# A weighted output projection moved one step later, into the banks of the scores, as three f16 products weighted by ScalarE

### What is the reference?

```python
# layer 0: x = x + tanh(g_xattn[0]) * attention(layernorm(x), ctx, ctx)      (16 heads of 8)
#          x = x + tanh(g_ffn[0]) * mixture(layernorm(x))                    (8 experts, top 2, capacity 1280)
# layer 1: x = x + tanh(g_xattn[1]) * banded_attention(layernorm(x), ctx, ctx)
#          x = x + tanh(g_ffn[1]) * _L1_ffn_ref(layernorm(x))
...
    def _L1_ffn_ref(hidden_states, sim_matrix, gates, q_proj, k_proj, v_proj, o_proj):
...
        HID, HD, E, MIN_E = (128, 128, 16, 2)
...
        b, t, c = hidden_states.shape
        rw = _gating(hidden_states, sim_matrix, gates).reshape(b, t, E)
        q = jnp.einsum('btc,ech,bte->bth', hidden_states, q_proj, rw)
        k = jnp.einsum('btc,ech,bte->bth', hidden_states, k_proj, rw)
        v = jnp.einsum('btc,ech,bte->bth', hidden_states, v_proj, rw)
        scale = 1.0 / math.sqrt(HD)
        scores = jnp.einsum('bqh,bkh->bqk', q, k) * scale
        if IS_CAUSAL:
            causal = jnp.tril(jnp.ones((t, t), dtype=bool))
            scores = jnp.where(causal[None], scores, -jnp.inf)
        attn = jax.nn.softmax(scores, axis=-1)
        ao = jnp.einsum('bqk,bkh->bqh', attn, v)
        out = jnp.einsum('bth,ehc,bte->btc', ao, o_proj, rw)
        return out
```

### What was edited?

- The product z of a tile is made one step later, between the banded attention's value products and the third part of `project`, into the four banks `psS`; it no longer uses `psR`, `psO` and `psP`.
- It is three f16 products (high by high, high by low, low by high) for each chunk in place of one f32 product. The output projections are split into `wo16` once, in `split_weights` of the first loop, and `aoT` is split into two f16 parts at each step, the high one by ScalarE and the low one by VectorE.
- `weight_outputs` moves from VectorE (four instructions of 128x512) to ScalarE (16 of 128x128 with a scale per row). `turn_shares` waits for it, chunk by chunk.
- The probabilities `pr` are turned as they are; the reciprocal of their sum goes into the weights `rwz` (128x16), with the scales of the f16 parts. `prn` is gone.
- The scaled copy of `qkv` moves from VectorE to the start of ScalarE's next step.
- The loops of SyncE, GpSimd, ScalarE and TensorE end one step later where they handle these results. The load of the output projections moves to the start of the program.

The diff, without most of its declarations:

```diff
 E_LAG = 3
-SUM_LAG = 5
+SUM_LAG = 6
 SPLIT_AT = 16
...
         w16 = sb("w16", [P, 2, E1, 3 * DM], F16)
-        widest = sb("widest", [P, 1])
-        exponent = sb("exponent", [P, 1], I32)
-        upscale = sb("upscale", [P, 1], I32)
-        upscale_f = sb("upscale_f", [P, 1])
+        widest = sb("widest", [P, 2])
+        exponent = sb("exponent", [P, 2], I32)
+        upscale = sb("upscale", [P, 2], I32)
+        upscale_f = sb("upscale_f", [P, 2])
+        ao_scale = sb("ao_scale", [P, 1])
+        z_scale = sb("z_scale", [P, 1])
         downscale = sb("downscale", [P, 1])
         wqkv = hres[:, T - 3 * E1:T, :].rearrange("p (e t) d -> p e t d", t=3)
-        wo1 = sb("wo1", [P, E1, DM])
+        wo32 = arena[:, 0:E1 * DM].rearrange("p (e d) -> p e d", e=E1)
+        wo16 = sb("wo16", [P, 2, E1, DM], F16)
         xs = part(0, E1, DM)
...
         prT = sb("prT", [P, P])
-        aoT = sb("aoT", [P, P])
+        aoT = sb("aoT", [P, 2, P], F16)
+        rwz = sb("rwz", [P, 2, E1])
+        turned_o = sc
         z = part(1, E1, DM)
...
         y_ps = psO[:, 272:400]
-        zb = (psR, psO, psP)
         lg_ps = psO[:, 400:400 + E1]
...
                 sp.dma_start(wqkv[:, :, e3, :], w.rearrange("e c h -> c e h")).then_inc(w32_in, 16)
+            sp.dma_start(wo32, o_proj.rearrange("e h c -> h e c")).then_inc(w32_in, 16)
             h_rows_d = h_rows.rearrange("(k j p) d -> k p j d", j=2, p=P)
...
                 store_h(slice(k, k + 1), hres[:, 2 * k:2 * k + 2, :])
-            sp.dma_start(wo1[:, :, :], o_proj.rearrange("e h c -> h e c")).then_inc(ewts, 16)
...
                     load_ctx2(k, off + 3)
-                if k is not None or 0 <= off - 6 < T:
-                    after(sp, res_s, number(k, off) - 5)
-                    sp.dma_start(tile(out_d, k, off - 6), result[:, (off - 6) % 2, :]).then_inc(res_out[(off - 6) % 2], 16)
-            run_steps(sp, -3, T + 5, -6, 3, step)
+                if k is not None or 0 <= off - 7 < T:
+                    after(sp, res_s, number(k, off) - 6)
+                    sp.dma_start(tile(out_d, k, off - 7), result[:, (off - 7) % 2, :]).then_inc(res_out[(off - 7) % 2], 16)
+            run_steps(sp, -3, T + 6, -7, 3, step)
             for s in res_out:
...
-                dve.wait_ge(w32_in, 48)
-                dve.tensor_reduce(widest[:, :], wqkv, AX.XYZ, ALU.max, apply_absolute_value=True)
-                dve.drain()
-                dve.tensor_copy(turned[:, :], widest[:, 0:1].broadcast_to([P, P])).then_inc(widths, 1)
+                dve.wait_ge(w32_in, 64)
+                dve.tensor_reduce(widest[:, 0:1], wqkv, AX.XYZ, ALU.max, apply_absolute_value=True)
+                dve.tensor_reduce(widest[:, 1:2], wo32, AX.XY, ALU.max, apply_absolute_value=True)
+                dve.drain()
+                dve.tensor_copy(turned[:, :], widest[:, 0:1].broadcast_to([P, P]))
+                dve.tensor_copy(turned_o[:, :], widest[:, 1:2].broadcast_to([P, P])).then_inc(widths, 1)
                 dve.wait_ge(widths_p, 1)
-                dve.tensor_reduce(widest[:, :], psR[:, 0:P], AX.X, ALU.max).then_inc(widths, 1)
+                dve.tensor_reduce(widest[:, :], psR[:, 0:2 * P].rearrange("p (w k) -> p w k", w=2), AX.X, ALU.max).then_inc(widths, 1)
                 dve.drain()
...
                 dve.tensor_scalar(upscale[:, :], exponent[:, :], -1.0, float((127 + 127 + 13) << 23), ALU.mult, ALU.add)
-                dve.tensor_scalar(downscale[:, :], exponent[:, :].bitcast(F32), 2.0 ** -13 / SHARE, None, ALU.mult)
-                dve.drain()
+                dve.tensor_scalar(downscale[:, :], exponent[:, 0:1].bitcast(F32), 2.0 ** -13 / SHARE, None, ALU.mult)
+                dve.tensor_scalar(z_scale[:, :], exponent[:, 0:1].bitcast(F32), tg[:, 3:4], 2.0 ** -13, ALU.mult, ALU.mult)
+                dve.drain()
+                dve.tensor_scalar(z_scale[:, :], z_scale[:, :], exponent[:, 1:2].bitcast(F32), None, ALU.mult)
+                dve.tensor_scalar(ao_scale[:, :], upscale[:, 0:1].bitcast(F32), 2.0 ** -13, None, ALU.mult)
                 dve.tensor_copy(upscale_f[:, :], upscale[:, :].bitcast(F32)).then_inc(scale_s, 1)
...
                 dve.scalar_tensor_tensor(w16[:, 1, :, :], w3, upscale_f[:, 0:1], w16[:, 0, :, :],
+                                         ALU.mult, ALU.subtract).then_inc(w16_s, 1)
+                dve.scalar_tensor_tensor(wo16[:, 1, :, :], wo32, upscale_f[:, 1:2], wo16[:, 0, :, :],
                                          ALU.mult, ALU.subtract).then_inc(w16_s, 1)
...
-            def weight_outputs(k, off, c):
-                i = number(k, off)
-                after(dve, z_p, i * 4 + c + 1)
-                if c == 0:
-                    after(dve, z_sum, i)
-                dve.scalar_tensor_tensor(z[:, 4 * c:4 * c + 4, :], zb[c % 3][:, :].rearrange("p (e d) -> p e d", e=4), tg[:, 3:4],
-                                         tile(rw, k, off)[:, 4 * c:4 * c + 4].unsqueeze(2).broadcast_to([P, 4, DM]),
-                                         ALU.mult, ALU.mult).then_inc(z_s, 1)
...
                 if has(-1 - E_LAG):
-                    after(dve, prT_p, m - 1)
-                    dve.tensor_scalar(prn[:, :], pr[:, :], screc[:, 0:1], None, ALU.mult).then_inc(pr_s, 1)
+                    after(dve, z_s, 4 * m - 8)
+                    dve.tensor_scalar(rwz[:, (off - 1 - E_LAG) % 2, :], tile(rw, k, off - 1 - E_LAG), screc[:, 0:1], z_scale[:, 0:1],
+                                      ALU.mult, ALU.mult).then_inc(rwz_s, 1)
                 if has(0):
...
                         keep_low_shares(m + 1, (off + 1 - E_LAG) % 2, c)
-                if has(-E_LAG):
-                    after(dve, qkv_p, m + 1)
-                    after(dve, ao_p, m - 1)
-                    after(dve, qkT_p, m)
-                    dve.tensor_scalar(qkv[:, (off - E_LAG) % 2, :], psP[:, 0:3 * DM], downscale[:, 0:1], None,
-                                      ALU.mult).then_inc(qkv_s, 1)
                 if has(1 - E_LAG):
...
                 if has(-1 - E_LAG):
-                    for c in range(4):
-                        weight_outputs(k, off - E_LAG - 1, c)
-                if not has(-1 - E_LAG):
-                    dve.drain()
-            run_steps(dve, -4, T + 4, -4, 4, step)
+                    after(dve, ao_s, m)
+                    dve.scalar_tensor_tensor(aoT[:, 1, :], psT[:, 0:P], ao_scale[:, 0:1], aoT[:, 0, :],
+                                             ALU.mult, ALU.subtract).then_inc(ao_lo, 1)
+                dve.drain()
+            run_steps(dve, -4, T + 4, -5, 4, step)
...
                 for e in range(0, E1, 4):
-                    w = act.activation(w16[:, 0, e:e + 4, :], wqkv[:, e:e + 4, :, :].rearrange("p e t d -> p e (t d)"),
+                    act.activation(w16[:, 0, e:e + 4, :], wqkv[:, e:e + 4, :, :].rearrange("p e t d -> p e (t d)"),
                                        ACT.Copy, scale=upscale_f[:, 0:1])
-                w.then_inc(w16_high, 1)
+                act.activation(wo16[:, 0, :, :], wo32, ACT.Copy, scale=upscale_f[:, 1:2]).then_inc(w16_high, 1)
...
+            def weight_outputs(k, off, c):
+                i = number(k, off)
+                after(act, z_p, i * 4 + c + 1)
+                if c == 0:
+                    after(act, rwz_s, i + 1)
+                    after(act, z_sum, i)
+                for e in range(4 * c, 4 * c + 4):
+                    w = act.activation(z[:, e, :], psS[:, c, (e % 4) * DM:(e % 4 + 1) * DM], ACT.Copy, scale=rwz[:, off % 2, e:e + 1])
+                w.then_inc(z_s, 1)
...
+                if has(-1 - E_LAG):
+                    after(act, qkv_p, m)
+                    after(act, ao_p, m - 2)
+                    act.activation(qkv[:, (off - 1 - E_LAG) % 2, :], psP[:, 0:3 * DM], ACT.Copy, scale=downscale[:, 0:1]).then_inc(qkv_s, 1)
                 if has(0):
...
                     after(act, sc_m, m)
-                    after(act, pr_s, m - 1)
+                    after(act, prT_p, m - 1)
+                    after(act, rwz_s, m - 1)
                     act.activation(pr[:, :], sc[:, :], ACT.Exp, bias=scmax[:, 0:1], accum_out=scsum[:, :]).then_inc(pr_e, 1)
+                if has(-2 - E_LAG):
+                    weight_outputs(k, off - 2 - E_LAG, 0)
                 if has(-1):
...
                     act.activation(gex[:, :], relu[:, :], ACT.Exp, bias=nomax[:, 0:1]).then_inc(g_ex, 1)
+                if has(-2 - E_LAG):
+                    for c in range(1, 4):
+                        weight_outputs(k, off - 2 - E_LAG, c)
                 if has(1 - E_LAG):
...
                     after(act, z_p, 4 * m - 4)
-                    act.copy(aoT[:, :], psT[:, 0:P]).then_inc(ao_s, 1)
+                    act.activation(aoT[:, 0, :], psT[:, 0:P], ACT.Copy, scale=ao_scale[:, 0:1]).then_inc(ao_s, 1)
                 if has(2):
...
-            run_steps(act, -4, T + 4, -4, 2, step)
+            run_steps(act, -4, T + 4, -5, 2, step)
...
```

(42 more changed lines are left out.)

### What did one profiled run look like?

One profiled execution on the slowest core, in us unless ns is written; L12 is line 12 of the kernel. 1 busy time (PEld: TensorE's weight loads), 2 busy tenths in 40 slices (PEclk: granted clock), 3 DMA queues, 4 the chain that ended last, 5 costly groups with the idle time before them and its releaser, 6 DMA issues.

```text
span 2137.9 us, 51836 instructions
## 1 busy us (share of the span) xinstructions
PE 1779.4 (83%) x15020; PEld 1325.0 (62%) x15020; DVE 1605.6 (75%) x4841; ACT 861.8 (40%) x2285; POOL 1015.3 (47%) x1504
## 2 busy tenths in 40 slices
PE   4969999920278866999999999999999999999997
PEld 3858888810167764666666666666666666666663
DVE  2777888858921116788888888888888888888874
ACT  2867888800033323333333333333333333333321
POOL 3323333310043335365665665665665665665554
PEclk9979999955589985999999999999999999999999
DMA  4000000010054631011011010110111011010000
GB/s 155 17 15 20 25 23 21 26 35 0 23 61 79 85 52 36 15 23 20 17 22 20 17 22 20 17 22 20 17 22 20 17 22 20 17 22 18 8 5 6
DMA packets 91182, 58.75 MB, mean 27 GB/s; under 512 B 16768, under 2 KB 82688, under 8 KB 91136
## 3 DMA queue, kind: packets, MB, share of 16 engines
q1 hardware_dynamic: 84480, 44.57, 7.2%
q0 software_dynamic: 6656, 13.64, 6.6%
HBM read 44.28 MB, written 13.89 MB: 27 GB/s over the span
## 4 chain that ended last, share of the span: by engine, by line
PE 54%; DVE 23%; issue 9%; DVEq 6%; DMA 3%; ACT 2%; POOL 1%; SPq 1%; POOLq 0%; ACTq 0%
PE psP L1584 13%; PE psO L1428 11%; PE psR L1420 7%; PE psS L1412 4%; DVE xsT L1083 4%; PE psR L1685 4%; PE psS L1547 3%; DVE arena L1093 2%; DMA rows_in<-h_rows,token 2%; ACT pT L1240 2%; DVE arena L925 2%; PE psR L1557 2%; PE psO L1557 1%; PE psP L1480 1%; PE psS L1606 1%
## 5 line engine op out<-in xcount | busy, mean ns | idle before, releaser
L1584 PE MATMUL psP<-w,xsT 128*128 128x384 f16 x3072 | 544.2, 327 | 1.8 <-issue 1.8
L1584 PEld LDWEIGHTS psP<-w,xsT 128*128 128x128 f16 x3072 | 295.3, 98 | 174.9 <-issue 6.1
L1240 ACT COPY pT<-psR 128x512 f32<-128x512 f32 x256 | 151.8, 593 | 460.1 <-PE psR L1420 460.1
L708 POOL TENSOR_TENSOR arena<-arena 128x512 f32<-128x512 f32 x192 | 249.6, 1300 | 91.9 <-DVE arena L1093 69.8
L1428 PE MATMUL psO<-vx,pT 128*64 128x18 f32 x4096 | 241.9, 215 | 1.5 <-ACT pT L1240 1.4
L1428 PEld LDWEIGHTS psO<-vx,pT 128*64 128x64 f32 x4096 | 229.1, 141 | 5.3 <-issue 1.5
L1685 PE MATMUL psR<-wo,aoT 128*128 128x512 f32 x256 | 142.4, 638 | 72.4 <-DVE arena L1093 39.0
L678 POOL TENSOR_TENSOR root<-veps,powr 128x3 f32<-128x3 f32 x70 | 62.0, 886 | 278.1 <-DVE veps L1174 277.9
L655 POOL DMA_INDIRECT rows_in<-h_rows,token x80 | 75.7, 946 | 246.8 <-DVE token L1042 144.6
L1420 PE MATMUL psR<-ident,es 128*128 128x128 f32 x1024 | 171.0, 292 | 19.4 <-ACT pT L1240 13.7
L772 DVE TENSOR_REDUCE mx<-psS 128x16 f32<-128x1024 f32 x128 | 156.5, 1223 | 19.3 <-PE psS L1412 12.7
(11 more groups left out here) (296 smaller groups left out, 3576.3 us busy)
## 6 DMA issues: line engine op xcount, KB each, us to landing
ctok<-in_ctx_dram SPq DMA_DIRECT2D x128, 64.0 KB, 1.8
vdup<-in_ctx_dram SPq DMA_DIRECT2D x128, 64.0 KB, 2.3
expert_rows<-rows_out SPq DMA_DIRECT2D x40, 128.0 KB, 2.0
h_rows<-hres SPq DMA_DIRECT2D x32, 128.0 KB, 1.8
arena<-in_L_ffn_W_dram SPq DMA_DIRECT2D x16, 256.0 KB, 4.2
out_dram<-result SPq DMA_DIRECT2D x64, 64.0 KB, 1.7
fetched<-expert_rows,fetch_row POOLq DMA_INDIRECT x128, 3.6
rows_in<-h_rows,token POOLq DMA_INDIRECT x80, 4.5
```

The lines of the kernel that those rows point to most:

```text
L708: pool.tensor_tensor(z[:, 0:4, :], z[:, 0:4, :], z[:, 4 * c:4 * c + 4, :], ALU.add).then_inc(z_half, 1)
L1240: act.copy(pT[:, b].rearrange("p g k -> p (g k)"), psR[:, :]).then_inc(pT_sb, 1)
L1584: w = pe.matmul(psP[:, 0:3 * DM], xsT[:, buffer, x_part, e, :], w16[:, w_part, e, :], start=(e == 0 and part == 0), stop=(e == E1 - 1 and ...
```

### How fast was the old version?

| what | before |
|---|---|
| median of 3 runs | 2127.72 us (2124.17 to 2130.78) |
| the profiled execution: time, span | 2139.8 us, 2137.9 us |
| granted TensorE clock, mean of the span; from 1080 to 2000 us | 0.928; 1.00 |
| busy over the span: TensorE, VectorE, ScalarE, GpSimd | 83%, 75%, 40%, 47% |
| busy in 1400 to 1600 us (200 us, the last loop): TensorE, VectorE, ScalarE, GpSimd | 187.0, 175.0, 73.4, 123.3 us |
| VectorE's weighting of one z chunk (L1093), mean | 743, 735, 735 ns (psR, psO, psP) |
| VectorE's low share of one chunk of inputs (L1083), mean | 676 ns |
| VectorE: `qkv` (L1216), `prn` (L1156), mean | 602, 286 ns |

### Did it help?

Run time went down by 3.3%.

The changed kernel takes 2059.01 us (median of 4 runs, 2056.75 to 2059.42) against 2128.65 us (median of 4 runs, 2124.17 to 2130.78): ratio 0.9666, 95% interval 0.9648 to 0.9683. It is 3.3% faster; the forecast was 2045 us.

What follows compares the result with a forecast made beforehand. The new ring through psS was taken to bound the gain in the last loop: 1.4 us a step times 64 = 90 us, less 11 us given back, from 2127.7 to 2049 us. It predicted 2045 us, range 1995 to 2095 us.

Steps and rivals of the forecast that it cites:

- the length of the step: Last loop: a step falls from 20.0 us to 18.4 to 19.5 us, taken as 18.6 us.
- Its sum: Whole kernel: 2127.7 us less 90 us in the last loop plus 11 us given back, 2049 us.
- Its rival: Last loop: ScalarE's weightings cost 0.4 us or more, step 20.3 us, about 2158 us; chance of slower 0.08.
- The ring through `psS`: Last loop: this new ring bounds the gain; next mask 9.3 to 10.4 us after the value products, 11.1 us before.
- `gex`: Last loop: ends 2.8 us after the value products; ScalarE may weight chunks 1 to 3 only behind it.
- the twelve weightings: Last loop, ScalarE behind `gex`: twelve activations at 0.27 to 0.36 us, 3.3 to 4.4 us.
- the rest of the step: Last loop, outside the stretch from value products to next mask: stays at 9.1 us.
- the gain of 64 steps: Last loop: 1.4 us gained a step, times 64, 90 us.
- the shorter products: Last loop, TensorE: 12 f16 products of 128x512 for z take an estimated 2.8 us, against 5.4 us including waiting.
- TensorE's own gain: Last loop: TensorE alone would gain about 2.5 us a step; the old z included 1.2 us of waiting.
- the ends: Given back: about 6 us for splitting output weights in the first loop, about 5 us for one more step at the end.

### Why was the prediction right?

The prediction said faster, 2045 us, with a range of 1995 to 2095 us; measured were 2059 us against 2129 us. The direction held, and the length of the step was forecast closely, in part because two misses in it offset each other. Its sum gave 2049 us; for the 2045 us it gave no reason. Its rival, that ScalarE's weightings cost 0.4 us or more each and make the step longer, did not come about: twelve of them followed each other every 0.27 us.

In this part z is the product of the attention output with the 16 output projections. The value products and, later in the same step, the band product are two blocks of TensorE in the banded attention (`psO<-vx,pT` and `psS<-band,ident_bf`); from one band product to the next is one step. The ring through `psS` is the chain of work that shares these four banks: z, ScalarE's weightings, the turned inputs, their low shares by VectorE, and the next band product.

**The main cause.** z left the end of the step, where it stood between VectorE's low shares and the next scores, and ScalarE took its weighting; the two only pay together. From the end of the value products to the next band product TensorE's stretch fell from 11.1 to 9.8 us, and the step in the middle of the loop from 20.01 to 18.72 us; the 63 steps of the last loop together give 78.5 us of the 80.2 us between the two profiled spans. (The medians are 70 us apart: the profiled execution of the kernel before was 11 us above its median, and where these lie is not shown.) With ScalarE's weighting alone, z left in its old place and banks, the kernel took 2128.9 us, a ratio of 0.9982 (0.9963 to 1.0001): the relief of VectorE alone gave nothing. With the new place and the weighting on VectorE it took 2257.7 us, a ratio of 1.0588; about 1.5 us of its step of 22.2 us were TensorE's lower clock, and by that estimate it would have been no faster than before without them either. With both, and z as f32 products as before, it took 2065.9 us, a ratio of 0.9694, nearly all of the gain. With the copy of `qkv` put back on VectorE it took 2058.7 us, so that copy is no part of the cause; the dropped `prn` (0.29 us of VectorE) was not tried alone. The old place costs because two chunks of z can only be made once VectorE has copied `qkv`, at the end of its longest chain of small instructions; this is its timeline in the kernel before:

```profile
1503.60 1.83 PE L1428 MATMUL psO<-vx,pT 128*64 128x18 f32 x32
...
1513.03 0.60 DVE L1216 TENSOR_SCALAR qkv<-psP,downscale 128x384 f32<-128x384 f32 x1
...
1513.83 1.02 PE L1685 MATMUL psP<-wo,aoT 128*128 128x512 f32 x2
...
1514.76 0.73 DVE L1093 SCALAR_TENSOR_TENSOR arena<-psR,tg,rw 128x512 f32<-128x512 f32 x1
...
1515.55 1.12 PE L1685 MATMUL psR<-wo,aoT 128*128 128x512 f32 x2 [0.70 <-DVE arena L1093]
...
1516.51 0.60 PE L1606 MATMUL psS<-band,ident_bf 128*128 128x256 bf16 x4
```

The new place costs too, unless VectorE is freed: z now lies in the banks in which the inputs are turned, so its weighting must come before them, in the middle of VectorE's chain. ScalarE, busy for 7.4 us of a 20 us step, has the time; VectorE has not.

**The ring through `psS`.** The prediction reckoned that the next band product would come 9.3 to 10.4 us after the value products, paced by ScalarE's weightings behind `gex`; it came after 9.8 us. Of its parts, `gex` ended 3.5 us after the value products (forecast 2.8), and the twelve weightings took 3.18 us (forecast 3.3 to 4.4), so a late start and shorter weightings offset each other. It took the rest of the step to stay at 9.1 us; that was a slip, as 20.0 less 11.1 is 8.9 us, and the rest is 8.9 us in both kernels. The step was forecast at 18.6 us and is 18.72 us. That the weightings pace it was only half right: with half as many of them, the steps in which VectorE's `moe` was held up stayed at 18.75 us, and only those in which it was not fell, to 18.04 us. So VectorE's own chain through `moe` is a second limit, and the prediction did not have it.

**Mis-sized: the gain of 64 steps.** The sum took 1.4 us a step and 64 steps, 90 us. It is 1.29 us in the middle of the loop and at most 78.5 us over 63 steps, as the first three steps of the loop take 8 to 11 us in both kernels and gain nothing. The sum also left out a wait: VectorE's `moe` (`fetched` times a gate plus `hres`, 128x128) grew from 347 to 1518 ns in the mean, since it now meets GpSimd's sums. With `moe` moved behind the shift of the scores the step was 18.46 us in the mean and the kernel took 2044.9 us, so the hold-up costs about 14 us.

**Mis-sized: the shorter products.** The prediction put TensorE's own gain at 2.5 us a step, 1.2 us of it waiting in the old place, and let the ring cut it down. z did get shorter, 2.76 us in place of 4.3 us, but that this counts in the step is what failed: with f32 products in the new place nine steps took 168.5 us, as with f16 products, and TensorE was busy 167.2 of them. TensorE had 0.8 us of idle time in a step and the longer products only filled it: it was busy 0.7 us longer.

**Mis-sized: the ends.** About 6 us were given back for splitting the weights in the first loop, and about 5 us for one more step at the end. The first loop, from its first to its last copy of `topv`, takes 379.0 us in place of 374.8 us, so 4.2 us. Little of that is the split itself: with f32 products, where the two instructions that split the output weights are left out and their widest value is still looked for, it takes 378.0 us. Where the other 3 us come from is not shown. The end, from the last band product on, takes 97.4 us in place of 101.7 us, and with f32 products it is as long as before (102.1 us). So no cost of one more step is seen there, and the f16 products save 4.7 us where few stages are left in the pipeline. The first band product of the last loop came between 800 and 811 us in the profiles of all runs, so of the few us ahead of it no more can be said.

**What stays open.** VectorE's stream and TensorE's ring are nearly tied in the changed kernel: VectorE takes up the value products 0.5 us after they are done, and TensorE is idle for 0.8 us of a step. With ScalarE's weightings cut to half their number the kernel took 2041.0 us, and its steps fell only where `moe` was not held up (0.35 us in place of 1.56 us). Shorter weightings and the freed `moe` were not tried together in every step, nor was a kernel without any conflict of VectorE and GpSimd, so how short the step can get is open.

### What carries over to other kernels?

Ask of a block of work not only how long it is but what stands ahead of it: in the old place half of z waited for the end of VectorE's chain, and in the new place 0.9 us more of products (3.70 in place of 2.76 us) left the step as it was. Moving work off a busy engine need not pay, even where that engine is busy for 17.5 of 20 us; here neither move paid by itself and both together gave 3.3%. When an engine is relieved, look at which of its instructions now meet another engine's.

### What did the runs show of the hardware?

**VectorE and GpSimd hold each other up.** A VectorE instruction of 0.35 us (`moe`) took 1.77 us and ended 0.16 us after a GpSimd sum of 1.28 us; behind the shift of the scores the same instruction took 0.34 us. In the other direction GpSimd's sum of 1.27 us took 3.36 us beside VectorE's 2.29 us `weigh`. VectorE's maxima and shift of the scores, which read PSUM, took 1.21 and 1.23 us beside GpSimd's sums, and the maxima take 1.23 us in the mean in the first loop, so they were not held up. The Trainium skill, SBUF — State Buffer, section "Who interferes with whom", says that a VectorE instruction with two SBUF inputs contends with a GpSimd instruction that reads SBUF, and one with at most one SBUF input, outside VectorE's faster two-port modes, does not; the traces agree on both, with the numbers just given (`moe` and `weigh` have two SBUF inputs).

**TensorE's clock.** With the weighting of z on VectorE, TensorE was idle for 3.0 us in a step, and the granted clock of the 3.3 us behind it was 0.52; in the next step it was 0.72 in the same 3.3 us and 0.89 in the 7 us behind them. Four band products took 1.03 us at the lower level and take 0.60 us in the changed kernel, which waits 0.36 to 0.5 us for a band product and whose clock was 1.00 in the same part of the loop. By the rest of the step, 10.5 us in place of 8.9 us, the lower clock cost an estimated 1.5 us of that run's 22.2 us.
